# A decoder layer on one core: GpSimd's order, the second softplus and the second half's norms are moved

**Profiler page.** One profiled execution on the slowest core, in us unless ns is written; L12 is line 12 of the kernel. 1 busy time (PEld: TensorE's weight loads), 2 busy tenths in 40 slices (PEclk: granted clock), 3 DMA queues, 4 the chain that ended last, 5 costly groups with the idle time before them and its releaser, 6 DMA issues.

```text
span 1030.0 us, 14456 instructions
## 1 busy us (share of the span) xinstructions
PE 946.4 (92%) x4648; PEld 775.9 (75%) x4648; DVE 654.2 (64%) x716; ACT 518.6 (50%) x1175; POOL 491.4 (48%) x264
## 2 busy tenths in 40 slices
PE   8979989869989867987789999999999999999998
PEld 6567677658767646876578888888888888888867
DVE  5597679999999897705454454454454445444665
ACT  4756665636555446324355455455444544545631
POOL 2135266555666753924155454445445444544421
PEclk9989999998999988999799999999999999999999
DMA  8444575445555534434144444444744444444302
GB/s 279 143 123 130 158 247 163 155 130 184 183 178 170 174 85 150 142 119 138 58 129 131 159 132 142 150 140 143 236 146 135 141 155 136 143 149 142 110 21 82
DMA packets 96725, 150.09 MB, mean 146 GB/s; under 512 B 10464, under 2 KB 35168, under 8 KB 96560
## 3 DMA queue, kind: packets, MB, share of 16 engines
q1 hardware_dynamic: 87888, 132.72, 40.2%
q10 hardware_dynamic: 8800, 16.91, 6.4%
HBM read 113.81 MB, written 35.78 MB: 145 GB/s over the span
## 4 chain that ended last, share of the span: by engine, by line
PE 57%; issue 15%; DVE 13%; POOL 11%; ACT 2%; DMA 1%; SPq 0%; ACTq 0%; DVEq 0%; POOLq 0%
POOL y L1277 9%; PE acc L412 8%; PE acc L414 8%; PE acc L413 8%; PE misc L413 6%; PE misc L412 6%; PE misc L414 6%; PE acc L615 6%; PE acc L640 5%; DVE misc L1086 3%; PE acc L605 3%; DVE w L1093 2%; DVE misc L1081 2%; POOL wv_lo L1264 1%; DVE y L1005 1%
## 5 line engine op out<-in xcount | busy, mean ns | idle before, releaser
L1296 POOL TENSOR_TENSOR wq_lo<-wq_raw,wq_hi 128x512 fp32r<-128x512 f32 x64 | 83.2, 1300 | 278.5 <-ACT wq_hi L894 278.5
L1277 POOL TENSOR_TENSOR y<-y,w 128x2048 f32<-128x2048 f32 x32 | 154.6, 4834 | 15.8 <-DVE w L1093 14.6
L1189 DVE TENSOR_TENSOR ot_lo<-acc,ot_hi 128x512 fp32r<-128x512 f32 x64 | 44.3, 692 | 176.9 <-ACT ot_hi L929 176.9
L1086 DVE TENSOR_TENSOR_SCAN misc<-dA,misc 128x2048 f32<-128x2048 f32 x32 | 141.7, 4429 | 12.0 <-ACT dA L727 9.0
L922 ACT ACTIVATE prob<-prob,negm 128x128 f32<-128x128 f32 x256 | 99.9, 391 | 96.0 <-DVE negm L1173 96.0
L412 PE MATMUL acc<-wv_hi,ctx_hi 128*128 128x512 f32 x256 | 106.7, 417 | 30.6 <-ACT vst L710 27.3
L412 PE MATMUL acc<-ctx_hi,wk_hi 128*128 128x512 f32 x240 | 98.1, 409 | 21.7 <-ACT kst L704 16.9
L727 ACT ACTIVATE dA<-dt_,negA 128x508 f32<-128x508 f32 x128 | 89.1, 711 | 57.2 <-DVE misc L1086 56.7
L412 PE MATMUL acc<-z_hi,wq_hi 128*128 128x512 f32 x256 | 106.2, 415 | 2.8 <-issue 2.7
L412 PE MATMUL misc<-wo_hi,ot_hi 128*128 128x512 f32 x256 | 107.8, 421 | 0.0
L911 ACT ACTIVATE q_sb<-acc 128x512 f32<-128x512 f32 x64 | 38.3, 598 | 133.6 <-PE acc L414 133.6
(11 more groups left out here) (155 smaller groups left out, 1974.2 us busy)
## 6 DMA issues: line engine op xcount, KB each, us to landing
k_scratch<-kst SPq DMA_DIRECT2D x64, 256.0 KB, 2.7
bc<-xp_scratch ACTq DMA_DIRECT2D x32, 512.0 KB, 5.1
v_scratch<-vst SPq DMA_DIRECT2D x32, 512.0 KB, 3.9
wq_raw<-in_wq SPq DMA_DIRECT2D x64, 256.0 KB, 3.3
k_sb<-k_scratch SPq DMA_DIRECT2D x64, 256.0 KB, 2.6
v_sb<-v_scratch SPq DMA_DIRECT2D x64, 256.0 KB, 2.7
wo_raw<-in_wo SPq DMA_DIRECT2D x64, 256.0 KB, 2.9
wraw<-in_wk SPq DMA_DIRECT2D x32, 256.0 KB, 5.4
```

The source lines that it names most:

```text
L1086: dve.tensor_tensor_scan(h_ps, flat(dA[k % 2][:, :, :, :]), h_ps, 0.0, ALU.mult, ALU.add).then_inc(da_free, 1)
L1277: pool.tensor_tensor(y_half(half), y_half(half), w[:, k % 2], ALU.add).then_inc(y_ready, 1)
L1296: pool.tensor_tensor(wq_lo[p][:], wq_raw[p][:], wq_hi[p][:].bitcast(F32), ALU.subtract).then_inc(wq_lo_done, 1)
```

**Old kernel.**

| what | value |
|---|---|
| median of three runs | 1029.57 us (1028.57 to 1031.54) |
| profiled execution, its own time | 1031.77 us |
| its span | 1030.0 us |
| PE busy | 946.4 us (92%) |
| DVE busy | 654.2 us (64%) |
| ACT busy | 518.6 us (50%) |
| POOL busy | 491.4 us (48%) |

**Reference program.**

```python
def layer(x, ctx, mask):                       # x, ctx: 8 x 128 x 512
    x = x + mamba(layernorm(x))                # 512 channels, state 16
    x = x + xattn(layernorm(x), ctx, mask)     # 32 heads of 128
    x = x + ffn(layernorm(x))                  # W plus 16 weighted rank-16 experts

def mamba(x):
    xp = x @ x_proj_w.T                        # 16 for dt, 16 for B, 16 for C
    dt = softplus(dt_in @ dt_proj_w.T + dt_proj_b)
    dA, dBx = exp(dt[..., None] * A), dt[..., None] * B * x[..., None]
    h[t] = dA[t] * h[t-1] + dBx[t];  y[t] = sum_n(h[t, :, n] * C[t, n])
    return y + D * x

def xattn(h, ctx, mask):
    h = rmsnorm(h) * ln_weight
    score = softmax(where(mask, q @ k.T + position_bias, -inf))
    return h_in + (score @ v) @ w_out.T        # q, k, v = h, ctx, ctx @ weights
```

**Patch.** GpSimd's low parts of the weights and its sums stand in an order worked out from the count of exponentials that ScalarE has put out at each slot (`due`, `split_slot`). Three more exponentials are put out ahead. The second half's softplus and its product with x move from VectorE to GpSimd, and the maximum and absolute value are taken by ScalarE from PSUM. The first half's residual sum moves to GpSimd. GpSimd makes the second group's low key weights only after the first softplus. The second half's transposes, residual, norms and their low part stand ahead of the first query, amid the last group's sums, with TensorE waiting for the last scan sum after five key sums; the low part is made by VectorE in one piece. ENTRY, the number of pipeline steps written out before the loop, goes from 10 to 4.

```diff
-ENTRY = 10
+ENTRY = 4
 KZ = 12
-ZSTEP = 5
-EARLY = 10
+Y_AT = 5
+Z_AT = KP + 2
+EARLY = 13
+def due(s):
+    return min(C * NSTEP, EARLY + 10 * (s - slot(1, 0)) // 9)
+def split_slot(m):
+    return slot(m // 2, 2) if m % 2 else slot(m // 2 - 1, KP + 2)
...
@@ TensorE
-            k_group(NG - 1)
-            v_group(NG - 1, range(KZ - KP))
+            k_group(NG - 1, range(Y_AT))
+            pe.wait_ge(y_ready, NSTEP)
+            for b in range(HB):
+                y_transpose(HB + b, misc[:, b]).then_inc(yt_ps, 1)
+            k_group(NG - 1, range(Y_AT, KP))
+            v_group(NG - 1, range(Z_AT - KP))
+            for c in range(C):
+                if c == 0:
+                    pe.wait_ge(yt_evac, HB)
+                z_transpose(1, c, misc[:, c]).then_inc(zt_ps, 1)
+            v_group(NG - 1, range(Z_AT - KP, KZ - KP))
...
@@ ScalarE
-                act.activation(dt_[:, 1, c], bank(DT + c)..., ACT.Identity, bias=dtb[:, c:c + 1])
+                act.activation(dt_[:, 1, c], r, ACT.Relu, bias=dtb[:, c:c + 1])
+                act.activation(u[:, 1, c], r, ACT.Abs, bias=dtb[:, c:c + 1]).then_inc(sum_evac, 1)
...
@@ VectorE
-                if k == 9:
-                    softplus_rest(1, flat(u[:, 1]))
-                if k == 12:
-                    softplus_sum(1)
-                if k == 13:
-                    times_x(1)
-                if k == 21:
-                    x1_sum(0)
...
             dve.wait_ge(y_ready, NSTEP - 1)
+            x1_sum_1()
+            x1_moments(1)
+            z_norm(1)
+            new_base(1)
+            dve.wait_ge(z_hi_done, 2)
+            dve.tensor_tensor(z_lo[:, 1], z_raw[:, 1], z_hi[:, 1].bitcast(F32), ALU.subtract)
...
-                if g == 1:
-                    x1_sum(1)
-                if g == 2:
-                    x1_moments(1)
-                if g == 3:
-                    z_norm(1)
-                if g == 4:
-                    new_base(1)
@@ GpSimd
+                if k == 6:
+                    softplus_1("rounded")     # v = (e + 1) - 1
+                if k == 7:
+                    softplus_1("rest")        # v = e - v
+                if k == 10:
+                    softplus_1("log")         # v = v + ln(1 + e)
+                if k == 11:
+                    softplus_1("sum")         # dt = max + v
+                if k == 12:
+                    softplus_1("times_x")     # u = dt * x
+                if k == 21:
+                    x1_sum_0()
+                if k == 30:
+                    low_z()
 
             low_w(1, wv_hi, wv_lo)
+            pool.wait_ge(u_done, 1)
             low_w(2, wk_hi, wk_lo)
...
-                upto = 1 + 29 * (m - 3) // 12
+                upto = NSTEP if m == 2 * NG - 1 else due(split_slot(m)) // C - 1
```

More of the change, by code:

```diff
@@ L220, in decoder_layer @@
         sp_log, sp_rest, sp_done, u_done = sem("sp_log"), sem("sp_rest"), sem("sp_done"), sem("u_done")
-        a_exp, a_neg = sem("a_exp"), sem("a_neg")
+        a_exp, a_neg, sp_one = sem("a_exp"), sem("a_neg"), sem("sp_one")
         y_ready, da_free, da_ready = sem("y_ready"), sem("da_free"), sem("da_ready")
@@ L515, in _ @@
             k_group(1, range(HB, KP))
-            pe.wait_ge(xp_evac, 2)
+            pe.wait_ge(sum_evac, XP + 1)
             for c in range(C):
@@ L590, in step @@
                     if known(g) and g == H:
-                        pe.wait_ge(z_lo_done, 1 + C)
+                        pe.wait_ge(z_lo_done, 2)
                     for c in range(C):
@@ L601, in step @@
                         pe.wait_ge(sum_evac, slot(NG, 0))
-                    if known(g) and ZSTEP < g <= ZSTEP + C:
-                        pe.wait_ge(z_evac, g - ZSTEP)
                     for b in range(HB):
@@ L623, in step @@
                     if known(g) and g == 3:
-                        pe.wait_ge(yt_evac, HB)
+                        pe.wait_ge(z_evac, C)
                     pe.wait_ge(ot_lo_done, g - 2)
@@ L641, in step @@
                     mm.then_inc(pv_done, 1)
-                if known(g) and ZSTEP <= g < ZSTEP + C:
-                    z_transpose(1, g - ZSTEP, psT).then_inc(zt_ps, 1)
             def behind(g):
@@ L648, in behind @@
                     v_sum(NG - 1, KZ - KP + 1)
-                    pe.wait_ge(y_ready, NSTEP)
-                    for b in range(HB):
-                        y_transpose(HB + b, misc[:, b]).then_inc(yt_ps, 1)
                 if g == 1:
@@ L717, in xp_store @@
             def xp_store(half):
-                act.wait_ge(xp_evac, half + 1)
                 act.dma_start(xp_dram[half].rearrange("a n t -> (a n) t"), xp_sb[R:RX, half]).then_inc(xp_stored, 16)
@@ L745, in softplus_1 @@
             def softplus_1(part):
-                r, e = dt_[:, 1], u[:, 1]
-                if part == "abs":
+                e = u[:, 1]
+                if part == "exp":
                     act.wait_ge(sum_evac, DT + C)
-                    act.activation(e, r, ACT.Abs).then_inc(sp_abs, 1)
-                elif part == "exp":
-                    act.wait_ge(sp_abs, C + 1)
                     act.activation(e, e, ACT.Exp, scale=-1.0).then_inc(sp_exp, 1)
@@ L773, in exps @@
                             load_bc(k + 1)
-                        if k == 7:
-                            softplus_1("abs")
-                        if k == 8:
+                        if k == 6:
                             softplus_1("exp")
-                        if k == 12:
+                        if k == 10:
                             softplus_1("log")
@@ L781, in exps @@
                             y0_copy(1)
-                        if k == 24:
+                        if k == 26:
                             inverse_root(3, both, of_half(0))
                 return max(done, upto)
-            def due(s):
-                return min(C * NSTEP, EARLY + 10 * s // 9)
             act.wait_ge(ident_done, 1)
@@ L808, in _ @@
             act.activation(xp_sb[0:RX, 0], misc[0:RX, 0], ACT.Copy).then_inc(xp_evac, 1)
+            act.wait_ge(xp_evac, 1)
             xp_store(0)
@@ L826, in _ @@
             b_copy(0)
+            v_copy(0, 2)
             act.wait_ge(a_neg, 1)
             emitted = exps(0, C)
-            v_copy(0, 2)
             v_copy(0, 3)
@@ L844, in xp_slot @@
                 act.wait_ge(sum_evac, XP + 1)
-                act.activation(tmp8[:, 1, 0:1], ident[:, 0:1], ACT.Copy).then_inc(xp_evac, 1)
                 xp_store(1)
             def dt_slot(c):
-                act.activation(dt_[:, 1, c], bank(DT + c).rearrange("p (b s) -> p b s", s=S), ACT.Identity,
-                               bias=dtb[:, c:c + 1]).then_inc(sum_evac, 1)
+                r = bank(DT + c).rearrange("p (b s) -> p b s", s=S)
+                act.activation(dt_[:, 1, c], r, ACT.Relu, bias=dtb[:, c:c + 1])
+                act.activation(u[:, 1, c], r, ACT.Abs, bias=dtb[:, c:c + 1]).then_inc(sum_evac, 1)
             def yt_slot(b):
@@ L859, in z_high, with split_wq @@
                 act.activation(z_hi[:, half, cs], z_raw[:, half, cs], ACT.Copy).then_inc(z_hi_done, 1)
+            def split_wq(g, p):
+                act.wait_ge(wq_in[p], in_count(g, p, 16))
+                if not known(g) or g > 1:
+                    act.wait_ge(q_done, g - 1)
+                act.activation(wq_hi[p][:], wq_raw[p][:], ACT.Copy).then_inc(wq_hi_done, 1)
             for g in range(1, NG):
@@ L878, in _ @@
                         z_high(0, slice(0, C))
-                    if j == 2:
+                    if g == NG - 1 and j == Y_AT:
+                        for b in range(HB):
+                            act.wait_ge(yt_ps, b + 1)
+                            act.activation(y_tok[:, HB + b], misc[:, b], ACT.Copy).then_inc(yt_evac, 1)
+                    if g == NG - 1 and j == Y_AT + 3:
+                        inverse_root(4, both, of_half(1))
+                    if g == NG - 1 and j == Z_AT + 1:
+                        split_wq(0, 0)
+                    if slot(g, j) == split_slot(2 * g + 1):
                         split_w(2 * g + 1, wv_hi)
-                    if j == KP + 2 and g < NG - 1:
+                    if g < NG - 1 and slot(g, j) == split_slot(2 * g + 2):
                         split_w(2 * g + 2, wk_hi)
-                    emitted = exps(emitted, due(slot(g, j) - slot(1, 0)))
+                    emitted = exps(emitted, due(slot(g, j)))
                     if j < KP:
@@ L887, in _ @@
                         v_copy(g, j - KP)
[L888 to L894, removed]
             def split_wo(g, p):
@@ L900, in split_wo @@
                 act.activation(wo_hi[p][:], wo_raw[p][:], ACT.Copy).then_inc(wo_hi_done, 1)
-            split_wq(0, 0)
+            for c in range(C):
+                act.wait_ge(zt_ps, c + 1)
+                act.activation(z_raw[:, 1, c], misc[:, c], ACT.Copy, scale=lnw[:, c:c + 1]).then_inc(z_evac, 1)
+            act.wait_ge(z_evac, C)
+            z_high(1, slice(0, C))
             def step(g, par, half):
```

(87 more changed lines are left out.)

**Outcome.** Run time went down by 4.0%.

| | before | after |
|---|---|---|
| median | 1029.07 us | 987.71 us (985.46 to 988.57) |
| ratio, 95% interval | | 0.9595, 0.9565 to 0.9625 |
| span of the profiled execution | 1030.0 us | 983.5 us |
| mean granted TensorE clock | 0.963 | 0.977 |
| PE, DVE, ACT, POOL busy, us | 946.4, 654.2, 518.6, 491.4 | 938.3, 621.3, 517.1, 504.4 |

The change takes 41.4 us off the median and 46.5 us off the span; the execution profiled before took 1031.77 us, longer than the timed ones, and the one after, 985.46 us, is the fastest of its four, so the spans overstate the gain by some 5 us. Two timelines of ScalarE split the gain in the span: the copies of the first query and of the last one (start, us, instruction), before and then after.

What follows compares the result with a forecast made beforehand. TensorE, with most work, was taken to be held up by the scan, which VectorE paces in the middle, and by idle time at the junction. 25 + 8 + 15 = 48 us gave 982 us, between 958 and 1010.

Steps and rivals of the forecast that it cites:

- 25 us of stops: Scan beside the projections, up to about 450 us: half of TensorE's 50.1 us lost to banks not emptied comes back.
- 8 us of clock: Same stretch, up to about 450 us: fewer TensorE stops hold the clock up, about 8 us, a guess.
- 15 us: Junction, 450 to 510 us: norms moved ahead of the first query give back 15 us of idle time and low clock.
- the softplus's 20 us: Middle of the scan, paced by VectorE: the second softplus, about 20 us with its smaller pieces, moves to GpSimd.
- A sum should less often stand behind a split that isn't due: GpSimd's queue in the scan: its order follows the count of exponentials; no size of its own given.
- the forecast's rival: GpSimd paces the scan; TensorE's wait for the last sum bares scan tail and norms: 1040 us; chance of slower 0.05.

**Why the total came out and its parts did not.**

The time fell from 1029.1 to 987.7 us, by 41.4 us, where 48 us (982 us) had been forecast, within the range of 958 to 1010. The sum came out by luck, because its errors balanced: ahead of the first query of the heads 25 us of stops and 8 us of clock were forecast and the traces show 21.9 us; behind it 15 us were forecast and the traces show 24.7 us.

**The main cause.** Two gains of about the same size. The first is the junction, where the second half's norms stood between the first softmaxes: with them put back there the kernel took 1007.5 us, so moving them ahead of the first query is worth 19.8 us. The other 21 us (1028.6 to 1007.5) come from a scan that holds TensorE up less: its stops for PSUM banks that ScalarE had not emptied fell from 50.1 to 28.1 us (29.0 us with the norms put back). Neither GpSimd's new order nor the longer lead (three more exponentials that ScalarE puts out ahead) brings those 21 us by itself. In the kernel before, the order alone gave 1025.5 us and with the longer lead 1024.2 us, 2 and 4 us less than the kernel before beside them; the other 17 us (1024.2 to 1007.5) came only with the rest: the second softplus and the first half's residual sum on GpSimd, an earlier start of the scan (63.23 to 59.41 us in the traces), and the first half's norms one or two scan steps later, which the description of the change does not name.

Where these 17 us fall can be read from ScalarE's 128 copies of the projection sums, in the trace with order and lead alone and in the trace with the norms put back. The 17th copy comes 4.9 us earlier (79.42 against 84.28 us), the 65th 4.8 us and the 89th 7.1 us; the 97th comes 17.4 us earlier:

```profile
350.89 0.60 ACT L704 ACTIVATE kst<-acc 128x512 f32<-128x512 f32 x1 [3.66 <-PE acc L414]
```

```profile
333.53 0.60 ACT L716 ACTIVATE kst<-acc 128x512 f32<-128x512 f32 x1 [1.52 <-PE acc L426]
```

So some 5 us were won at the start, none more up to the 65th copy, which spans the second softplus, 2 us up to the 89th, and 10 us just before the 97th, among the first half's norms: there TensorE stopped for 7.91 and 5.00 us with order and lead alone, and for 2.48 us with the rest. With the softplus alone put back on VectorE the 97th copy comes at 331.97 us, no later than in the changed kernel (332.73). The residual sum and the later norms are what is left for these 10 us; no run took them back, so this is argued by elimination and not shown. And the rest pays only beside the new order: with the old order, all else kept, the kernel took 1067.2 us, slower than before the change; with the lead at its old value too, 1006.8 us with the old order and 975.8 us with the new one, 31.0 us apart.

**The softplus: the step that failed.** The forecast took VectorE for the pace of the scan and the softplus's 20 us for the main relief. The pieces did leave VectorE; put back there alone, they cost 2.4 us of the median time (7.2 us by the profiled spans). The price was too high to begin with. On VectorE the five pieces took 22.9 us (2.86 + 6.58 + 4.56 + 6.57 + 2.28), but the longest three lay beside these passes of GpSimd, in the kernel before:

```profile
176.60 12.22 POOL L1277 TENSOR_TENSOR y<-y,w 128x2048 f32<-128x2048 f32 x2
...
205.34 15.95 POOL L1277 TENSOR_TENSOR y<-y,w 128x2048 f32<-128x2048 f32 x3
```

The five pieces of the first softplus, of the same size and with no such pass beside them, took 10.4 us in the kernel after (1.23 + 2.29 + 2.30 + 2.29 + 2.29). So by this estimate more than half of the 22.9 us was standing for GpSimd, not work. On GpSimd the pieces took 25.6 us (7.09 + 4.54 + 4.64 + 4.62 + 4.67). Nor was the pace VectorE's alone: in the scan VectorE, GpSimd and ScalarE wait for each other in a ring.

**The order: right in kind, wrong in how it pays.** "A sum should less often stand behind a split that isn't due" is what happened: VectorE's waits for sums went from 22.0 us to none. But the same took place with the order alone, and gained 2 us: ScalarE then still waited 37.9 us for the scan, and TensorE still lost 38.8 us to banks. Beside the rest of the change, with the old lead, the order is worth 31.0 us. Taking one wait out of the ring paid only once the other waits were shorter too.

**The 25 us and the 8 us of clock.** 25 of the 50.1 us of stops were to come back: 22.0 did. The 8 us beside them, called a guess, were too many: the first query's copy came 21.9 us earlier in all. A smaller gain of this kind is in the traces. With the norms put back the same 1621 matmuls ahead of the first query kept TensorE busy for 393.1 us, against 396.8 us before; so 3.7 us by this estimate came from a higher clock.

**The junction: mechanism right, size too small.** 15 us were forecast from 16 us of idle TensorE in 450 to 510 us; 19.8 us were measured by putting the norms back, 24.7 us are what the traces show from the first query to the last one. The idle time came out as forecast: between the copies of these two queries it fell from 17.0 to 2.2 us, by 14.8 us. What the sum left out is busy time, which fell from 499.9 to 490.0 us: 32 small transposes moved ahead of the first query, and matmuls no longer run at the low clock, granted at 0.73 in 480 to 510 us before and 1.00 now.

**What the forecast left out: the lead.** Three more exponentials ahead were passed over. They cost: with ScalarE's lead back at 10 exponentials instead of 13 the changed kernel took 975.8 us, 11.9 us less. In the kernel before, the lead alone made 1076.2 us, since GpSimd's old order, a fixed ratio, then parks it before a low part of the weights that isn't due while VectorE needs a sum (79.2 us of such waits against 22.0). In the changed kernel no such wait is left, and the stops for banks are 28.1 against 24.3 us. By the spans the lead costs 9.2 us there, and 9.1 us of it (435.62 against 426.54) lie before the first query: TensorE is idle for 2.8 us more, and the same 1661 matmuls keep it busy for 398.5 instead of 392.1 us. All of it arises between ScalarE's 33rd and 57th copies of the projection sums (135.44 to 213.73 us, against 136.10 to 204.59). There TensorE stops for 3.34 and 3.41 us, and the granted clock is 0.94, 0.95 and 0.94 in the three stretches of 30 us from 120 to 210 us; with the lead at 10 its longest stops there are 2.40 and 1.43 us, and the clock is 1.00 in all three. At the second stop ScalarE stood 5.77 us for the loads of the scan's inputs B and C, a wait that is 43.0 us in all with the longer lead and 33.6 us with the old one. Why the longer lead makes these loads late was not tested.

**The other side.** In the forecast's rival TensorE's new wait for the last scan sum was to lay the scan's tail bare, with GpSimd as the pace. It did not in the changed kernel, where no stop stands at it, but with the old order it did, for 12.5 us, with the long lead (1067.2 us) and the short one (1006.8 us). The mechanism was real; the order is what kept it away.

**What to carry to other kernels.**

Where an engine that works in order serves two others, work out the place of each piece in its queue from the counter that paces the others, not from a ratio of its own: here the ratio fitted one lead only, and three exponentials more turned it into a loss of 48 us. In a ring of waits one freed engine may give little until the other waits are shorter too (the order gave 2 us alone and 31 us beside the rest), so test the parts together and each undone, and test constants that came along with the change: one of them cost 11.9 us of a gain that could have been 52. Before a busy time is booked as work to be moved, look at what ran beside it: 22.9 us here held about 10 us of work. Here it paid to put the second half's norms where TensorE still had sums to do, and such a gain is to be summed to the end of the disturbed stretch, with the matmuls at the low clock as well as the idle time.

**What the runs showed of the hardware.**

Some VectorE pieces stand for as long as a GpSimd pass runs beside them, and the profile shows them as busy. In the kernel before, on VectorE and on GpSimd:

```profile
51.81 6.59 DVE L1057 TENSOR_TENSOR dt_<-dt_,rest 128x2048 f32<-128x2048 f32 x1
```

```profile
51.24 5.01 POOL L1264 TENSOR_TENSOR wk_lo<-wraw,wk_hi 128x2048 fp32r<-128x2048 f32 x1 [15.02 <-ACT wk_hi L694]
```

In the kernel after GpSimd waits for the first softplus before this pass, and the piece takes its own time:

```profile
51.97 2.29 DVE L1053 TENSOR_TENSOR dt_<-dt_,rest 128x2048 f32<-128x2048 f32 x1
```

6.59 us is what is left of GpSimd's pass (to 56.25 us) and then 2.29 us, within 0.15 us. A small piece can stand as long: in the kernel after, a norm's piece of 128x8, which took 0.17 us elsewhere, took nearly as long as the sum beside it, on VectorE and on GpSimd:

```profile
335.39 4.43 DVE L1004 TENSOR_SCALAR tmp<-tmp 128x8 f32<-128x8 f32 x1
```

```profile
335.23 4.57 POOL L1275 TENSOR_TENSOR y<-y,w 128x2048 f32<-128x2048 f32 x1 [4.73 <-DVE w L1083]
```

Pieces in a row can each stand: in the changed kernel with the old order, a norm's four pieces took 14.78 us beside three passes of GpSimd (395.87 to 409.86 us), where they took 1.92 us in the changed kernel:

```profile
395.37 14.78 DVE L1008 TENSOR_SCALAR y<-base,mv,rstd 128x512 f32<-128x512 f32 x4
```

Not every piece stands. In the kernel after, a product that reads one of its inputs from PSUM (`misc`) lay inside a GpSimd pass from 82.14 to 86.73 us and took its usual time:

```profile
82.63 2.29 DVE L1083 TENSOR_TENSOR w<-misc,bc 128x2048 f32<-128x2048 f32 x1
```

This agrees with the Trainium skill, "SBUF — State Buffer", section "Who interferes with whom": a VectorE instruction with two inputs in SBUF, or one in a two-port performance mode, shares a pair of ports with GpSimd that one of them holds for a whole instruction while the other stands still, and which one stands is decided by who came first.

GpSimd's pass with one input took 7.09 us where its passes of the same size with two inputs took 4.54 to 4.67 us; on VectorE the one-input piece of the first softplus took 1.23 us. Why was not tested.
